# The transposes of the next chunk's normalised x, moved behind tile 7's full products in a mixture-of-experts stage

### Which function is being tuned?

```python
def _expert(x, gw, uw, dw):
    return jax.nn.silu(x @ gw) * (x @ uw) @ dw          # 192 -> 384 -> 192
...
    t = t + _L1_ffn_ref(_ln_t(t), ...)
...
    shared_out = _expert(x, shared_gate, shared_up, shared_down)
    routing_probs = jax.nn.sigmoid(x @ router_w + routing_bias)
    scores, indices = jax.lax.top_k(routing_probs, 2)
    scores = scores / scores.sum(axis=-1, keepdims=True)
    combine_w = (jax.nn.one_hot(indices, 3) * scores[..., None]).sum(axis=-2)
    ...                                                  # three routed experts, computed for every token
    combined = jnp.einsum('ebsh,bse->bsh', out_e, combine_w)
    return shared_out + combined
```

### What does the change do?

In tile 6 of a chunk the transposes of the next chunk's `xn` no longer follow; they stand in tile 7, behind its full products and ahead of the `down` of expert 1. The number of instructions and their operands are the same on every engine, and no other engine's order changes.

```diff
                         if j == 3:
                             pe.wait_ge(t_drained[1], B)
+                    if j == 7 and following:
+                        moe_transposes(n + 1, 1 - u)
                     if e and m == 1:
                         down(n, e - 1)
-                    if j == 6 and following:
-                        moe_transposes(n + 1, 1 - u)
```

### Where does the old version spend its time?

How to read it: one execution, slowest core, us unless ns; L and a number is a source line. 1 busy time by engine, 2 the same in 40 slices (tenths; PEclk the granted TensorE clock), 3 DMA queues, 4 the chain that set the end, 5 groups by cost and what they waited for, 6 DMA issues and landing times.

```text
span 738.3 us, 17428 instructions
## 1 busy us (share of the span) xinstructions
PE 679.0 (92%) x6083; PEld 441.2 (60%) x6083; DVE 507.4 (69%) x1254; ACT 450.3 (61%) x812; POOL 314.7 (43%) x420
## 2 busy tenths in 40 slices
PE   7999777698987999999999999999999999999997
PEld 4777444476666566666666556555555555565654
DVE  6889699978888788888887454645554555455443
ACT  6765799967754767777777644445454545454442
POOL 6537336474765243542430133434343333434332
PEclk9898799999998999999999999999999999999999
DMA  8500000035478344453440000000000000000000
GB/s 235 143 2 1 0 1 0 0 77 208 157 246 252 99 135 118 135 129 100 128 123 17 1 1 1 23 1 24 1 21 0 21 0 21 0 11 10 0 23 22
DMA packets 58250, 45.92 MB, mean 62 GB/s; under 512 B 6415, under 2 KB 50255, under 8 KB 58195
## 3 DMA queue, kind: packets, MB, share of 16 engines
q1 hardware_dynamic: 56380, 40.99, 19.4%
q0 software_dynamic: 1824, 4.33, 2.0%
HBM read 28.40 MB, written 15.73 MB: 60 GB/s over the span
## 4 chain that ended last, share of the span: by engine, by line
PE 57%; DVE 19%; ACT 7%; issue 7%; DMA 5%; POOL 3%; SPq 1%; DVEq 1%; ACTq 0%; POOLq 0%
PE S L1962 12%; PE Z L1994 8%; PE S L1994 6%; PE Z L1877 4%; PE T L1780 4%; DMA qa<-negm 3%; PE S L1865 3%; PE S L1753 2%; DVE xn L1189 2%; DVE mx L1077 2%; POOL turned L718 2%; PE Z L1753 2%; PE S L1650 2%; PE Z L1865 1%; PE S L1888 1%
## 5 line engine op out<-in xcount | busy, mean ns | idle before, releaser
L794 POOL TENSOR_TENSOR hl<-hf,hh 128x512 f16<-128x512 f32 x96 | 111.0, 1156 | 207.0 <-ACT hh L1564 207.0
L1077 DVE TENSOR_REDUCE mx<-T 128x2 f32<-128x512 f32 x192 | 125.2, 689 | 23.8 <-PE T L1780 23.2
L1564 ACT ACTIVATE hh<-hf 128x512 f16<-128x512 f32 x96 | 60.5, 630 | 81.5 <-DVE hf L1280 81.5
L1962 PE MATMUL S<-wdown,hh 128*128 128x192 f16 x744 | 86.9, 246 | 0.0
L1527 ACT ACTIVATE prob<-S 128x512 f32<-128x512 f32 x128 | 72.5, 593 | 22.2 <-PE S L1865 21.0
L1994 PE MATMUL S<-T,wgu 128*128 128x512 f16 x336 | 79.4, 379 | 0.2
L1994 PE MATMUL Z<-T,wgu 128*128 128x512 f16 x336 | 79.5, 379 | 0.0
L1280 DVE TENSOR_TENSOR hf<-Z,sg 128x512 f32<-128x512 f32 x48 | 33.0, 687 | 66.0 <-ACT sg L1560 65.6
L1780 PE MATMUL T<-ka,qa 112*128 112x256 f16 x384 | 75.1, 277 | 2.7 <-DVE mx L1077 1.5
L1962 PEld LDWEIGHTS S<-wdown,hh 128*128 128x128 f16 x744 | 63.1, 98 | 10.0 <-issue 5.9
L1280 DVE TENSOR_TENSOR hf<-S,sg 128x512 f32<-128x512 f32 x48 | 33.1, 690 | 50.2 <-ACT sg L1560 50.2
(11 more groups left out here) (287 smaller groups left out, 1467.7 us busy)
## 6 DMA issues: line engine op xcount, KB each, us to landing
qk_rows<-qk SPq DMA_DIRECT2D x12, 512.0 KB, 5.0
qk_rows<-rel SPq DMA_DIRECT2D x8, 512.0 KB, 3.4
qa<-qk_rows SPq DMA_DIRECT2D x32, 128.0 KB, 2.8
qa<-qk_rows SPq DMA_DIRECT2D x16, 256.0 KB, 3.6
x<-in_x SPq DMA_DIRECT2D x8, 384.0 KB, 4.7
out<-x SPq DMA_DIRECT2D x7, 384.0 KB, 2.6
qk_rows<-rel SPq DMA_DIRECT2D x8, 256.0 KB, 4.5
qa<-qk_rows SPq DMA_DIRECT2D x32, 64.0 KB, 2.8
```

Source lines behind the costliest of these rows:

```text
L794: gp.tensor_tensor(hl[:, e % 2, m, :], hf[:, m, :], hh[:, e % 2, m, :], ALU.subtract).then_inc(h_lo, 1)
L1077: dve.tensor_reduce(mx[:, o, :, h], m_ring[h % 2].rearrange("p (t k) -> p t k", t=2), AX.X, ALU.max).then_inc(m_drained, 1)
L1564: act.activation(hh[:, e % 2, m, :], hf[:, m, :], ACT.Copy).then_inc(h_hi, 1)
L1962: last = pe.matmul(d_bank[half][:, t * C:(t + 1) * C], h[:, e % 2, m, tok], wdown[:, w, e, m, :], start=(k == m == 0), stop=(k == 2 and m ...
```

### What were the times without the change?

| what | value |
|---|---|
| time, median of 3 | 740.64 us |
| the profiled execution's own time | 740.11 us |
| its span in the profile | 738.3 us |
| PE busy | 679.0 us (92%) |
| DVE busy | 507.4 us (69%) |
| ACT busy | 450.3 us (61%) |
| POOL busy | 314.7 us (43%) |
| PE's share of the chain that ended last | 57% |
| MoE, 530 to 560 us: PE, DVE, ACT, POOL busy | 28.61, 15.69, 14.23, 11.90 us of 30.00 |
| granted TensorE clock in those 30 us | 1.00 of full speed |

### Did it help?

Run time went down by 1.5%.

The kernel took 729.84 us (median of 4 executions, 728.58 to 733.09), against 740.65 us (median of 4, 739.4 to 744.98) of the kernel before: a ratio of 0.985, 95% interval [0.981, 0.989]. In these executions it is faster by 10.8 us, more than the 8.0 us that were forecast. The profiled execution took 730.8 us, its span is 729.0 us.

What follows compares the result with a forecast made beforehand. The prediction took TensorE to bound the MoE: 740.64 us less 8.3 us of idling gives 732.3 us, and 0.3 us taken back for small waits makes 732.6 us, with a range of 731.2 to 735.2 us.

Steps and rivals of the forecast that it cites:

- the wait and its cause: In the MoE, TensorE idles seven times before the transposes until VectorE has normalised the next chunk, 8.3 us in all.
- That TensorE sets the MoE's time: In the MoE, TensorE is busy 28.61 of 30.00 us, the next engine 15.69 us; its idle time counts nearly in full.
- That tile 7's full products are long enough to cover the wait: They take 1.73 us, need nothing from the normalised chunk, and would end some 0.55 us after the normalising.
- its main term: TensorE's idling before the transposes in seven MoE chunks, 8.3 us, taken off 740.64 us to give 732.3 us.
- The prediction had the transposes cost 0.93 us in either place: On TensorE, the transposes take 0.93 us in the old or new place, so no work is added.
- it put the down products at 638.8: In a steady chunk, the down products after the transposes would begin near 638.8 instead of 640.04 us.
- The 0.3 us taken back: Small waits on VectorE's product later in the chunk give back 0.3 us, moving 732.3 to 732.6 us.
- The range: Whole kernel time between 731.2 and 735.2 us, around a forecast of 732.6 us.
- The way to a slower kernel: Transposes ahead of the down products delay VectorE's combining and tile 8's release, 0.4 us in seven chunks: 743.5 us; slower 0.02.
- tile 7's gate product would be complete 2 us sooner: In tile 7, the gate product is complete 2 us sooner, so ScalarE's copies behind it should start earlier.

### Why was the prediction wrong: the wait and its cause were right, its size was read too small?

**The main cause.** TensorE stood still seven times in the MoE, once in each chunk but the last, because the transposes stood in its stream before VectorE had normalised what they read, and everything behind them waited too. The change lets tile 7's full products run in that time. The MoE, from the attention's projection products right ahead of it to the end of the span, went from 324.54 to 315.33 us, 9.2 us. Counted from the first gate product, it went from 323.70 to 314.50 us. With the transposes left in the old place, but reading an `xn` that was normalised a chunk earlier, it took 314.78 us, so that 8.92 of the 9.20 us came back with the order unchanged; with the transposes one step later still, behind the down products, it took 314.39 us. What counts is thus whether `xn` is ready when TensorE comes to it; the place itself is worth 0.28 us.

**That TensorE sets the MoE's time, so that idle time in its stream counts nearly in full: right.** It counted in full, and more.

**That tile 7's full products are long enough to cover the wait: right.** It was said that they take 1.73 us and end 0.55 us after the normalising. After the change they start at 629.43 us, the transposes follow at 631.17 us, 1.74 us later, and `xn` is complete at 630.61 us, 0.56 us ahead. The room is indeed no more than that: with the normalising moved back by one tile's product, the transposes idled 1.38 us in each of six chunks and 1.35 us in the first, and the kernel took 741.83 us, no faster than before the change.

**The sum: its main term was too small.** The prediction took the 8.3 us of idling as the gain. The chunks became shorter by 1.54 us once and by 1.26 to 1.28 us six times, 9.2 us in all. The missing 0.9 us are two things.

About 0.6 us are what a wait costs beside its idle time. With the transposes in the old place and `xn` long ready, a steady chunk was 1.23 or 1.24 us shorter than before, where the idle column had shown 1.16 us, and the first chunk 1.54 us, where it had shown 1.35 us. The recorded end of a matmul is later than the moment at which the next group can start. After the change the last halves product ends by the record at 629.12 + 0.38 = 629.50 us, and the full products start at 629.43 us, 0.07 us ahead of that end; the last full product of tile 7 ends by the record at 629.43 + 1.90 = 631.33 us, and the transposes start at 631.17 us, 0.16 us ahead. Where the engine has to wait, that overlap is lost and the idle column does not hold it. The Trainium skill says, in "Perfetto Trace Analysis" under "Tensor Engine Instruction (MATMUL, LD_WEIGHTS)", that the profiler estimates a TensorE instruction's end and does not observe it; the 0.16 us agrees. It also says, in "TensorE: Matmul & The Clock Gate" under "Step-by-step: what each phase is for", that one matmul's drain overlaps the next one's fill; the start of the transposes ahead of the recorded end agrees.

About 0.3 us came with the new place. In the steady chunk, by starts: from the last halves product to the next group it was 1.53 us and is 0.31 us (1.22 us, the wait and its overlap); the transposes took 0.93 us and take 0.87 us (0.06 us); the full products took 1.73 us and take 1.74 us; together 1.27 us. The prediction had the transposes cost 0.93 us in either place.

The prediction had the better number in hand: it put the down products at 638.8 in place of 640.04 us, 1.24 us in a chunk, which times seven is 8.7 us, and then summed up the idle column instead.

**The 0.3 us taken back, for small waits on VectorE's product later in the chunk: wrong.** That product held up TensorE's halves products no more than before (weight loads 13.2 us in 28 waits in both traces, matmuls 0.9 us in six).

**The range: it left too little room for executions that differ.** 9.2 us off 740.64 us would have been 731.4 us, inside the 731.2 to 735.2 us that were given, so the mis-sized sum alone does not lead out of it. The measured median was 729.84 us, 10.8 us below that of before. The profiles show no more than 9.2 us of this in the MoE, and the code ahead of it is the same. Where the other 1.6 us lie was not shown, as only one execution of the four was profiled, but executions differ ahead of the MoE by more than that. In six profiles, of five kernels that are alike up to the MoE, the first gate product starts anywhere from 413.65 to 420.51 us. In the latest of them 4.2 us of the delay against the kernel after had come about before 77 us, with a granted clock of 0.77 in place of 0.97 from 40 to 60 us. In six more executions the changed kernel's median was 733.0 us, 7.4 us below the kernel before; in the profiles its MoE was 314.50 us long both times, counted from the first gate product. Over all ten executions of it the median is 732.6 us, the very number that was forecast: whether the time fell inside the range hung on which executions were taken, and that agreement would have been luck, as the MoE's gain was 9.2 us and not the forecast's 8.0. Why the clock is granted differently from one execution to the next was not tried.

**The way to a slower kernel did not happen.** The fear was that the transposes, right ahead of the down products, hold up VectorE and with it tile 8. Counted from the start of the last halves product of tiles 6 and 7, VectorE's product of tile 8 started 10.04 us later before (635.85 to 645.89 us) and 8.77 us later after (629.12 to 637.89 us), sooner by the same 1.27 us. It was also said that tile 7's gate product would be complete 2 us sooner, and so ScalarE's copies earlier. Counted in the same way, tile 7's full products started 2.15 us sooner (2.46 and 0.31 us later), ScalarE came to the gate product 1.74 us sooner (4.39 and 2.65 us), as it was still at the split of tile 6's product, and its copies started 1.75 us sooner (6.28 and 4.53 us). None of this is needed for the gain: with the transposes behind the down products ScalarE had to wait for them, and the MoE was no longer.

### What carries over to other kernels?

In a stream that one engine works through in order, put work whose operand is late behind work that is ready, and look for a piece at least as long as the wait. Read the gain from the starts of the neighbouring groups, with the wait and without it, rather than from the idle column: here 8.3 us of idling were worth 8.9 us with the order unchanged, and 9.6 us of idling cost 11.05 us where they were put back. When the difference is about one per cent, compare the length of the stage that was changed as well as the time of the whole kernel, for the stages ahead may differ by as much on their own.

### What did the runs show of the hardware?

- A wait on TensorE costs its idle time and the overlap that it breaks up. Behind a pair of half-row products, whose records overlap the next group's start by 0.07 us (629.12 + 0.38 against 629.43 us), it cost 0.07 us more than its idling (1.23 against 1.16 us in a steady chunk, the transposes in one and the same place with and without the wait). Behind a run of full products, whose records overlap it by 0.16 us, it cost about 0.2 us more (1.54 against 1.35 us in the first chunk, 1.59 against 1.38 us in a steady chunk with the wait put back).
- The eight transposes took 0.87 us up to the next group straight behind full products or down products, and 0.93 us behind the half-row products, with a wait and without, and behind full products with a wait (0.90 us in the first chunk). In the cases with 0.93 us their first weight load started together with the first transpose (634.09 us in the old place without a wait, 639.75 us in the new one with it), in the new place without a wait 0.22 us ahead of it (630.95 against 631.17 us); that this is the reason was not tested.
- The mean granted clock in one and the same early stretch, 40 to 60 us, differed from one execution to another, TensorE busy throughout in all. In the six profiles it was 1.00, 0.99, 0.97, 0.91, 0.91 and 0.77, and the first hidden products of the feed-forward layer started at 71.8, 72.5, 72.6, 73.6, 75.5 and 76.8 us. In the MoE it was 1.00, and the changed kernel's MoE took 314.50 us in both of its profiles.
